# Expert outputs are added to the residual in memory, with the gate applied in ScalarE's copy

## The edit

Each row's gate is computed in the router's stage and travels in a second extra column beside its code (a row has 258 values instead of 257). ScalarE's copy of an expert's results out of PSUM takes that gate as its scale. GpSimd's scatter adds into the residual in memory: for layer 0 a copy of x made from the input by one DMA, for layer 1 the output tensor, into which x is stored ahead of the experts. Both choices of a row now have the same target, so the first scatter of an expert waits until all scatters of the expert before have landed. The second table, its zeroing, and VectorE's multiply and add of rows are gone. After layer 0 the residual is loaded back in eight DMAs of 128 KB; after layer 1 nothing follows the scatters. Expert 0's rows are not loaded any more, only their codes and gates, after expert 1's rows. In each layer's first expert the transposes of expert 1's rows stand behind two of the three down tiles.

```diff
 DROP = 4096
-ROW = D + 1
+ROW = D + 2
 NOWHERE = 4096
...
     for k in range(TOPK):
-        c[:, C_CODE + k * NT:C_CODE + (k + 1) * NT] = k * S + P * np.arange(NT)[None, :] + i[:, None] - NOWHERE
+        c[:, C_CODE + k * NT:C_CODE + (k + 1) * NT] = P * np.arange(NT)[None, :] + i[:, None] - NOWHERE
     c[:, C_NOWHERE:C_NOWHERE + 3] = NOWHERE
...
     disp = [nc.dram_tensor(f"dispatched{l}", [NSLOT, ROW], F32).ap() for l in range(2)]
-    routed = nc.dram_tensor("expert_rows_by_assignment", [TOPK * S, D], F32).ap()
+    residual = nc.dram_tensor("residual", [S, D], F32).ap()
+    total = [residual, out.rearrange("b s d -> (b s) d")]
     with ExitStack() as ctx:
...
                 sp.dma_start(dsp[b][:, 2, :], disp[l][bass.ds(e * CAP + CAP - P, P), :]).then_inc(s_dsp[b], 16)
+            def load_codes(l):
+                sp.dma_start(dsp[0][:, 0:2, ROW - 2:ROW], disp[l][0:2 * P, ROW - 2:ROW].rearrange("(t p) d -> p t d", p=P)).then_inc(s_dsp[0], 16)
+                sp.dma_start(dsp[0][:, 2, ROW - 2:ROW], disp[l][CAP - P:CAP, ROW - 2:ROW]).then_inc(s_dsp[0], 16)
             def zero_dispatch(l):
...
             sp.dma_start(const[:, C_ROPE:C_END], const_in[:, C_ROPE:C_END]).then_inc(s_rope, 16)
+            sp.dma_start(residual.rearrange("(p j) d -> p j d", p=P), x_in.rearrange("b (p j) d -> (b p) j d", p=P)).then_inc(s_total[0], 16)
             def experts(l):
...
                 sp.wait_ge(s_scat, 16 * TOPK * NT * (l + 1))
-                for b in range(2):
-                    load_dispatch(l, b, b)
-                if l == 0:
-                    sp.dma_start(routed.rearrange("(p j) d -> p j d", p=P),
-                                 zeros[:, None, 0:D].to_broadcast([P, TOPK * S // P, D])).then_inc(s_routed0, 16)
+                load_dispatch(l, 1, 1)
+                load_codes(l)
                 with sp.Fori(0, NE // 2 - 1) as i:
...
                     sp.wait_ge(s_placed[b], 48 * (NE // 2) * (l + 1))
+            def load_joined():
                 for t in range(NT):
-                    sp.dma_start(yg[:, t, :, :], routed.rearrange("(k t p) d -> p t k d", k=TOPK, p=P)[:, t, :, :]).then_inc(s_routed[t], 16)
+                    sp.dma_start(x[:, t, :], residual[bass.ds(t * P, P), :]).then_inc(s_joined[t], 16)
+            def set_output():
+                for g in range(NG):
+                    sp.wait_ge(s_xn, 2 * NT + GT * (g + 1))
+                    rows = total[1].rearrange("(t p) d -> p t d", p=P)
+                    sp.dma_start(rows[:, g * GT:(g + 1) * GT, :], x[:, g * GT:(g + 1) * GT, :]).then_inc(s_total[1], 16)
             experts(0)
+            load_joined()
+            set_output()
             experts(1)
-            out_rows = out.rearrange("b (t p) d -> p (b t) d", p=P)
-            for t in range(NT):
-                sp.wait_ge(s_xf, t + 1)
-                sp.dma_start(out_rows[:, t, :], x[:, t, :]).then_inc(s_out, 16)
-            sp.wait_ge(s_out, 16 * NT)
             for l in range(2):
                 sp.wait_ge(s_zeroed[l], 16)
-            sp.wait_ge(s_routed0, 16)
         @block.gpsimd
...
                         pool.wait_ge(s_slot, NG * l + t // GT + 1)
+                        pool.wait_ge(s_gate, NG * l + t // GT + 1)
                     for k, r in enumerate((rows1, rows2)):
...
                         pool.wait_ge(s_placed[b], 48 * (n // 2))
+                    pool.tensor_copy(yscale[b][:, :], dsp[b][:, :, D + 1])
                     pool.tensor_tensor(placef[b][:, :], dsp[b][:, :, D], const[:, C_NOWHERE:C_NOWHERE + 3], ALU.add).then_inc(s_placef, 1)
                     pool.wait_ge(s_placef, n + 1)
                     pool.tensor_copy(place[b][:, :], placef[b][:, :]).then_inc(s_place, 1)
                     pool.wait_ge(s_place, n + 1)
+                    if e == 0:
+                        pool.wait_ge(s_total[l], 16 * (l + 1))
+                    if n >= 1:
+                        pool.wait_ge(s_placed[1 - b], 48 * ((n + 1) // 2))
                     for st in range(3):
                         pool.wait_ge(s_yfree, 2 + 3 * n + st + 1)
                         pool.indirect_dma_start(
-                            out=routed, out_offset=bass.IndirectOffsetOnAxis(ap=place[b][:, st:st + 1], axis=0),
-                            in_=ysb[b][:, st, :], in_offset=None, bounds_check=TOPK * S - 1, oob_is_err=False).then_inc(s_placed[b], 16)
-                if l == 0:
-                    pool.wait_ge(s_routed0, 16)
+                            out=total[l], out_offset=bass.IndirectOffsetOnAxis(ap=place[b][:, st:st + 1], axis=0),
+                            in_=ysb[b][:, st, :], in_offset=None, bounds_check=S - 1, oob_is_err=False, compute_op=ALU.add).then_inc(s_placed[b], 16)
                 for e in range(NE):
...
                             act.wait_ge(s_placef, n + 1)
-                        act.activation(ysb[b][:, st, :], pbank(6 + (3 * b + st) % 2)[:, 0:D], ACT.Copy).then_inc(s_yfree, 1)
+                        act.activation(ysb[b][:, st, :], pbank(6 + (3 * b + st) % 2)[:, 0:D], ACT.Copy, scale=yscale[b][:, st:st + 1]).then_inc(s_yfree, 1)
                 split_hi(NE * l, 0)
...
                         mm.then_inc(s_h, 1)
-                def down(n, b):
+                def down(n, b, tiles):
                     pe.wait_ge(s_whi, 8 * n + 8)
                     pe.wait_ge(s_wlo, 8 * n + 8)
-                    for st in range(3):
+                    for st in tiles:
                         s0 = min(st * P, CAP - P)
...
                         transpose_rows(n + 1, 1 - b)
-                    down(n, b)
-                with pe.Fori(0, NE // 2 - 1) as i:
+                    down(n, b, range(3))
+                n = NE * l
+                up(n, 0)
+                down(n, 0, range(2))
+                transpose_rows(n + 1, 1)
+                down(n, 0, range(2, 3))
+                step(1, 1, True)
+                with pe.Fori(1, NE // 2 - 1) as i:
                     for b in range(2):
...
                 pr, rt = probs[:, ts, :], rtmp[:, :, ts, :]
-                dve.tensor_scalar(kept[:, :, ts], pos[:, :, ts], float(CAP), None, ALU.is_lt)
                 dve.wait_ge(s_gexp, NG * l + g + 1)
                 dve.tensor_reduce(gsum[:, ts], pr, AX_X, ALU.add)
                 link(dve.tensor_tensor(rt, onehot[:, :, ts, :], pr[:, None, :, :].to_broadcast([P, TOPK, GT, NE]), ALU.mult))
                 dve.reciprocal(grec[:, ts], gsum[:, ts])
                 link(dve.tensor_reduce(gval[:, :, ts], rt, AX_X, ALU.add))
-                link(dve.tensor_tensor(gval[:, :, ts], gval[:, :, ts], grec[:, None, ts].to_broadcast([P, TOPK, GT]), ALU.mult))
-                link(dve.scalar_tensor_tensor(gate[:, :, ts], gval[:, :, ts], 0.5, kept[:, :, ts], ALU.mult, ALU.mult))
+                dve.scalar_tensor_tensor(rows1[:, ts, D + 1], gval[:, 0, ts], 0.5, grec[:, ts], ALU.mult, ALU.mult)
+                dve.scalar_tensor_tensor(rows2[:, ts, D + 1], gval[:, 1, ts], 0.5, grec[:, ts], ALU.mult, ALU.mult).then_inc(s_gate, 1)
             def experts(l):
...
                 split_lo(NE * l, 0, 0)
-                for g in range(NG):
-                    gates(l, g)
                 split_rows(NE * l)
...
                 step(NE - 1, 1, False)
-            def combine(l, t):
-                dve.wait_ge(s_routed[t], 16 * (l + 1))
-                link(dve.scalar_tensor_tensor(x[:, t, :], yg[:, t, 0, :], gate[:, 0, t:t + 1], x[:, t, :], ALU.mult, ALU.add))
-                if l == 0 and t % GT > 0:
-                    stats(t - 1)
-                ins = dve.scalar_tensor_tensor(x[:, t, :], yg[:, t, 1, :], gate[:, 1, t:t + 1], x[:, t, :], ALU.mult, ALU.add)
-                if l == 1:
-                    ins.then_inc(s_xf, 1)
-                elif t % GT < GT - 1:
-                    mark(ins)
-                else:
-                    link(ins)
-                    link(stats(t))
             def lambdas():
...
                     for t in range(g * GT, (g + 1) * GT):
-                        combine(0, t)
+                        dve.wait_ge(s_joined[t], 16)
+                        ins = stats(t)
+                    link(ins)
                     layer_norm(1, g)
...
                 router(0, g)
+                gates(0, g)
             experts(0)
             lambdas()
             attention()
             for g in range(NG):
                 router(1, g)
+                gates(1, g)
             experts(1)
-            for t in range(NT):
-                combine(1, t)
 # ---- launch: one core; inputs and outputs as the reference has them ----
```

More of the change, by code:

```diff
@@ L217, in build @@
         base = sb("base", [P, TOPK, NT])
-        kept = sb("kept", [P, TOPK, NT])
         slotf = sb("slotf", [P, TOPK, NT])
         slot = sb("slot", [P, TOPK, NT], I32)
-        gate = sb("gate", [P, TOPK, NT])
         with ExitStack() as scope:
@@ L227, in sbe @@
                 return scope.enter_context(nc.sbuf_tensor(name, shape, dt))
```

(11 more changed lines are left out.)

## The program it belongs to

```python
x = x + 0.5 * ffn(layernorm(x), Wg, w1, w2)
x = x + attn(layernorm(x), ...)
x = x + 0.5 * ffn(layernorm(x), Wg, w1, w2)

def ffn(x, Wg, w1, w2):          # 8 experts, top 2, capacity 320 rows each
    probs = softmax(x @ Wg)
    gate_vals, expert_idx = top_k(probs, 2)
    # each kept (row, choice) gets a place in its expert; rows past the capacity are dropped
    dispatched = x[dispatch_mask % S].reshape(8, 320, 256)
    h = relu(einsum('ecd,edf->ecf', dispatched, w1))     # 256 -> 1024
    expert_out = einsum('ecf,efd->ecd', h, w2)           # 1024 -> 256
    rerouted[dispatch_mask] = expert_out                 # [2, S, 256]
    return einsum('ks,ksm->sm', gate_vals * kept, rerouted)
```

## Baseline

| | |
|---|---|
| median of 3 runs | 827.84 us (825.61 to 829.31) |
| the profiled execution, own time | 822.85 us |
| its span | 821.0 us |
| busy: TensorE, VectorE, ScalarE, GpSimd | 705.6, 616.3, 482.5, 373.8 us |
| chain of waits by engine | PE 55%, DVE 13%, ACT 12%, issue 9%, DMA 6%, POOL 3% |
| mean granted TensorE clock | 0.939 |
| one scatter of results on GpSimd (48 of them) | 1096 ns |
| load of 256 KB of result rows, issue to landing | 4.9 us |
| split of an expert's rows on VectorE (two operations) | 821 and 825 ns |
| split of a quarter of w1 on VectorE | 683 ns |

### One profiled run, no edit

One profiled execution on the slowest core, in us unless ns is written; L12 is line 12 of the kernel. 1 busy time (PEld: TensorE's weight loads), 2 busy tenths in 40 slices (PEclk: granted clock), 3 DMA queues, 4 the chain that ended last, 5 costly groups with the idle time before them and its releaser, 6 DMA issues.

```text
span 821.0 us, 14704 instructions
## 1 busy us (share of the span) xinstructions
PE 705.6 (86%) x4876; PEld 593.0 (72%) x4876; DVE 616.3 (75%) x1551; ACT 482.5 (59%) x1132; POOL 373.8 (46%) x602
## 2 busy tenths in 40 slices
PE   5769999955859999999999999999996787999991
PEld 4569999953546677666676677666775667999991
DVE  5745666538869999999999999999986774675653
ACT  2234565521377888787888888787863333554540
POOL 1622212213546667666666676666640271123111
PEclk9979999986969999999999999999998688999997
DMA  9876647941000000000000000000000028535305
GB/s 207 297 248 209 220 151 231 264 149 40 0 1 2 1 1 1 2 1 1 1 2 2 1 2 1 1 2 1 3 1 0 8 94 268 167 134 162 116 11 166
DMA packets 47805, 65.02 MB, mean 79 GB/s; under 512 B 4230, under 2 KB 41098, under 8 KB 47744
## 3 DMA queue, kind: packets, MB, share of 16 engines
q1 hardware_dynamic: 43904, 55.95, 22.4%
q0 software_dynamic: 3840, 8.32, 2.8%
HBM read 47.53 MB, written 18.91 MB: 81 GB/s over the span
## 4 chain that ended last, share of the span: by engine, by line
PE 55%; DVE 13%; ACT 12%; issue 9%; DMA 6%; POOL 3%; SPq 1%; POOLq 0%; DVEq 0%
PE ps L983 9%; ACT exps_ L706 8%; PE ps L944 6%; PE ps L867 6%; PE ps L868 5%; PE ps L869 5%; DVE nmax L1257 5%; PE ps L958 5%; PE ps L850 4%; PE ps L849 4%; PE ps L851 4%; POOL dispatched L495 3%; DMA dispatched<-zeros 2%; DVE exps_ L1277 2%; ACT weightsT L720 2%
## 5 line engine op out<-in xcount | busy, mean ns | idle before, releaser
L706 ACT ACTIVATE exps_<-ps,nmax 128x1024 f32<-128x1024 f32 (+7 forms) x256 | 191.2, 747 | 47.1 <-DVE nmax L1257 46.7
L1257 DVE TENSOR_REDUCE nmax<-ps 128x1 f32<-128x1024 f32 (+7 forms) x256 | 190.9, 746 | 32.7 <-PE ps L945 32.7
L565 POOL TENSOR_SCALAR exps_<-exps_,zlam,zrec 128x1024 f32<-128x1024 f32 (+7 forms) x128 | 121.1, 946 | 115.1 <-DVE zrec L1263 113.3
L944 PE MATMUL ps<-kst,qst 128*128 128x512 f32 (+3 forms) x384 | 131.2, 407 | 24.2 <-ACT exps_ L706 23.3
L983 PE MATMUL ps<-weightsT,vst 128*32 128x128 f32 x1152 | 149.2, 275 | 0.3 <-ACT weightsT L720 0.3
L515 POOL DMA_INDIRECT xpert_rows_by_assignment<-ysb,place x48 | 52.6, 1096 | 184.3 <-ACT ysb L640 169.1
L1166 DVE SCALAR_TENSOR_TENSOR hlo<-ps,hhi 128x320 fp32r<-128x320 f32 x128 | 63.0, 492 | 90.0 <-ACT hhi L632 90.0
L983 PEld LDWEIGHTS ps<-weightsT,vst 128*32 128x32 f32 x1152 | 115.2, 109 | 20.3 <-issue 11.1
L867 PE MATMUL ps<-w2hi,hhi 128*128 128x256 f32 x384 | 109.4, 285 | 0.0
L868 PE MATMUL ps<-w2lo,hhi 128*128 128x256 f32 x384 | 107.9, 281 | 0.0
L869 PE MATMUL ps<-w2hi,hlo 128*128 128x256 f32 x384 | 107.9, 281 | 0.0
(11 more groups left out here) (146 smaller groups left out, 1274.6 us busy)
## 6 DMA issues: line engine op xcount, KB each, us to landing
w1raw<-in_L_ffn_w SPq DMA_DIRECT2D x16, 1024.0 KB, 5.3
w2raw<-in_L_ffn_w SPq DMA_DIRECT2D x16, 1024.0 KB, 8.4
dispatched<-zeros SPq DMA_DIRECT2D x2, 2570.0 KB, 19.9
dsp<-dispatched SPq DMA_DIRECT2D x16, 257.0 KB, 5.1
rows<-xpert_rows_by_assignment SPq DMA_DIRECT2D x16, 256.0 KB, 4.9
dsp<-dispatched SPq DMA_DIRECT2D x16, 128.5 KB, 5.0
xpert_rows_by_assignment<-zeros SPq DMA_DIRECT2D x1, 2048.0 KB, 9.6
x<-in_L_attn_x SPq DMA_DIRECT2D x2, 512.0 KB, 5.0
```

The source lines that it names most:

```text
L565: pool.tensor_scalar(e1, e1, zlam[:, b:b + 1], zrec[:, b, 1:2], ALU.mult, ALU.mult).then_inc(s_scaled, 1)
L706: act.activation(ex[u % UB][s][:, 0:n], score_region(u, s)[:, 0:n], ACT.Exp, bias=nmax[:, u % UB, s:s + 1], scale=1.0, accum_out=zsum[:, u ...
L944: pe.matmul(o[:, a:b], q, keys, start=True, stop=(b < n))
L1257: dve.tensor_reduce(nmax[:, u % UB, s:s + 1], score_region(u, s)[:, 0:n], AX_X, ALU.max, negate=True).then_inc(s_nm, 1)
```

## Forecast, written ahead of the run

TensorE was taken to bound the expert layers, except in waits for rows and at the ends, where rows go through memory. 827.8 - 10.5 - 13.2 - 1.3 + 2 = 804.8 us; predicted 804.5 us, range 795 to 813 us.

## On the chip

New time over old: 0.967, so faster.

| | before | after |
|---|---|---|
| median of four runs | 827.6 us | 800.83 us (797.4 to 801.84) |
| ratio | | 0.967, 95% interval 0.964 to 0.970 |
| span of the profiled execution | 821.0 us | 795.6 us |
| GpSimd busy | 373.8 us | 400.5 us |
| VectorE busy | 616.3 us | 600.9 us |

Both profiled executions were the fastest of their kernel (822.85 us before, not one of the four in the table, and 797.4 us after), so both spans stand a little low against the medians.

What follows compares the result with a forecast made beforehand.

Steps and rivals of the forecast that it cites:

- the term for the first experts: First expert of both layers: new order, earlier rows and later gates together gain 10.5 us.
- the order: First expert of each layer: two of three down tiles put into TensorE's wait for expert 1's rows gain about 5.8 us.
- earlier rows: First expert of each layer: expert 1's rows, being loaded first, land about 1 us earlier.
- The forecast chain: First experts: VectorE's split of expert 1's rows and w1, with the transposes about 5.7 us, sets the start of up.
- The gates in the router's stage: Before the experts: the first scatter waits for gates, 0.6 us later in layer 0, nearer 2 us in layer 1.
- The end of layer 1: After the last scatter lands: load, joins and store, 13.2 us, all go; 1 us taken back for adding scatters.
- The end of layer 0: After layer 0: the load stays at 4.68 us, only joins go, about 1.3 us; 1 us taken back.
- Adding scatters: Each layer's end: a scatter that adds may land later than one that writes, costing 1 us.
- the feared case: All experts: slow adding scatters, each expert waiting for the one before; at 16 us a scatter, about 848 us.

## Looking back

### Why the prediction was right

The prediction was 804.5 us in a range of 795 to 813 us; 800.83 us were measured, against 827.6 us before. The sum held by luck: two terms missed by a little over 3 us each, in opposite directions, and inside the term for the first experts two more misses nearly cancelled. Between the two traces 25.4 us are gained where the terms add to 23.0 us; of the 2.4 us between, 1.2 us lie in the first experts and 1.1 us in the steady experts, for which there was no term.

**The main cause.** The kernel is 27 us faster for two reasons. The larger is the first expert of each layer: putting two down tiles of expert 0 into TensorE's wait for expert 1's rows cut the stretch from the transposes of expert 1's rows to those of expert 2's from 18.5 to 13.8 us in layer 0 and from 18.0 to 13.1 us in layer 1, 9.7 us in all; with the earlier landing of expert 1's rows it is 11.7 us. With the transposes put back ahead of all of down in the changed kernel, it took 810.8 us: 9.7 us of the gain were gone. The second is the rows' way back at the end of layer 1, where load, joins and store went: 9.0 us. Layer 0's end gives 3.65 us. The gains at the two ends are read from the traces; no run took them apart.

**The first experts, forecast 10.5 us, 11.7 us in the trace.** The forecast had 5.8 us a layer from the order, and 2 us from earlier rows less 0.6 and 2 us for the gates, about 11 us, which it put at 10.5. The order gave 4.8 and 4.9 us, and the earlier rows, net of the gates, gave 0.65 and 1.3 us. Two things in the account of the order did not hold.
- It was said that VectorE's split of rows and weights would set when expert 1's up begins, 5.7 us after the rows, with the third down tile at 2.8 us at full clock inside it. The split did end 5.7 us after the start of the transposes in layer 0, but TensorE was later: after 3 us of idleness it ran the tile at 0.21 us a matmul and a granted clock of 0.55, in 5.0 us instead of 2.8, and up began 6.6 us after the start of the transposes. The trace before had shown these 0.21 us behind its own wait. In layer 1 the tile first waited 0.9 us for its bank: ScalarE empties it, with the gates that GpSimd takes from the load of expert 0's codes, and that load is now the last to land. Then the tile took 4.2 us, and up began 5.9 us after the start of the transposes. The forecast chain did show in another kernel (the old one with the new order and the zeroing of the second table moved ahead): VectorE's split ended last there, and up began 5.5 us after that point.
- It wasn't said that the new order needs another part of the change. The third tile uses a PSUM bank again that ScalarE must have emptied; ScalarE waits for GpSimd's slot numbers, and GpSimd waited 13 us for the zeroing of the second table, as it had in the kernel before. With the order alone the old kernel gained only 5.0 us (823.9 us against 828.85 us), in the trace all of it in layer 1; in layer 0 the third tile stood 4.8 us. With the zeroing moved early as well it gained 11.6 us, and with the zeroing moved alone 1.0 us, within the noise. The change removes the zeroing with the table, so that this wait is gone.

**The gates in the router's stage, forecast to delay the scatters of rows by 0.6 and nearly 2 us, against rows that land 1 us earlier.** In layer 0 the last of these scatters began 1.57 us later than before, but the rows landed 0.65 us earlier, as expert 1's rows are loaded first: from the last scatter's start to the transposes it took 6.1 us instead of 8.35. In layer 1 the first scatter came 2.0 us later behind the router's first transposes, as forecast, the last one 1.0 us later, and the rows still landed 1.3 us earlier in the trace (5.9 us instead of 7.75 from the last scatter's start to the transposes). So loading them first gave about 2 us a layer, twice the forecast.

**The end of layer 1, forecast 13.2 us less 1 us, measured 9.0 us.** This term was too large, by 3.2 us. The sum took the time after the last landing as going to zero. But the program isn't over when the last scatter has landed (792.1 us): GpSimd's drain, the last instruction of its program, runs on to 795.4 us. Before, load, joins and store ran longer than the drain did. When GpSimd waited for the landing first, the drain still took 4.3 us and nothing was won (802.37 us).

**The end of layer 0, forecast 1.3 us less 1 us, measured 3.65 us.** This is the term that was too small, by about as much. The load doesn't stay: with half the bytes it took 2.46 us instead of 4.68 us. The joins gave about 2.3 us (from the landing that ended the chain's wait to the first normed tile 4.9 us before, 2.7 us after); the adding scatter cost 0.9 us.

**Adding scatters, forecast 1 us each at the ends.** Landing took 3.12 instead of 2.20 us after layer 0. With scatters that write in their place the kernel took 801.57 us, the same as with adds, and an expert the same 15.87 us. So the feared case, in which each expert's wait for the one before holds TensorE, did not come: the scatters land within 2.7 to 12.6 us, where it needed 16 us, and run beside matmuls that don't need them. The wait between experts is needed for the sum: the Trainium skill, "DMA: Bandwidth & Descriptors", section "Rules for kernel authors", says that an accumulating DMA reads its destination and writes it later, and that another write which lands in between is lost. No run here left that wait out.

### What to carry to other kernels

Before work is moved into a wait, follow every resource that the moved work uses again (here a PSUM bank) back to what frees it: here that was a DMA for which GpSimd had waited 13 us before without any cost to TensorE, and in the old kernel it took about half of the new order's gain. The time of work behind a wait should be taken at the clock that the trace shows behind such a wait, not at the full one. A term "everything after the last landing goes" should be checked against the engines' instructions at the program's end, as something hidden behind the old tail may come to light. And a load with half the bytes isn't "a load that stays": take its bytes from the profile too.

### What the runs showed of the hardware

- GpSimd's drain at the program's end, behind an indirect DMA, took 7.8 us when that DMA wrote, 6.25 us when it added, and 4.3 us when its landing had been waited for. Counted from the end of the DMA's own instruction it was 6.6 us when the DMA wrote and 4.5 us when it added. SyncE's took 13 ns.
- An indirect scatter of 128 rows of 1 KB took GpSimd 0.98 us when it wrote and 1.56 us when it added (medians), and landed 0.9 us later, at the end of layer 0.
- A wait of TensorE of 3 us was followed by a stretch of 4.8 us at a mean granted clock of 0.55. Behind a wait of 7.2 us in the kernel before, the granted clock was 0.50 in the transposes, and the down matmuls then took 0.21 us each for 3.6 us, 0.11 us later on.
- The experts between the second transposes and the last copy of each layer took 0.5 to 0.6 us less in each layer with the change. In layer 0 two experts of the kernel before took 16.18 us instead of 15.87 us, and nothing here explains it.
